# Filler products in TensorE's first gaps and another order of the work, in a four-layer transformer kernel on one core

### What is the reference?

```python
x = L0(x, cond, ctx)   # modulated LN, rotary self-attention (16 heads of 8) under a block mask, cross-attention to 77 tokens, MLP (gelu)
x = L1(x, cond, ctx)   # LN, one-head attention to 77 tokens, router over 3 experts, gated sum of expert MLPs
x = L2(x, ctx, cond)   # modulated LN on both sides, 16-head cross-attention, residual
x = L3(x, cond, ctx)   # modulated LN, 16-head self-attention, cross-attention, MLP (gelu)
```

### Which lines change?

It has three parts. In the set-up block, TensorE gets 24 products of `ones` with `ones` (fp32, 128x128 by 128x128, into `pv_banks[0]`), which wait for the memset of `ones` alone (a new semaphore `set_dve`). In the planner, a step that starts on TensorE before the first `pv` is planned, and to which the planner gives a gap of over 2 us on TensorE, is noted with int((gap - 1) / 0.22) fillers; TensorE issues as many of the same products ahead of the step. And the numbers in `EAGER`, `URGE`, `TABLE_KEPT`, `FAIR` and `CAP` are others, so the order is another. The fillers do not enter the planner's clock. No result reads what they write.

```diff
-TABLE_LOAD, TABLE_KEPT = 1.3, -143.9017
+WARM, WARM_FIRST = .22, 24
+TABLE_LOAD, TABLE_KEPT = 1.3, -155.5521
-EAGER = {"chain": 0.401623, "rows": 0.078331, "max": 0.046568, "exp": 0.072625, "pv": -0.094903, "tables": 0.309366}
-URGE = ((1.14777, 0.54963, 0.02607, -0.20371, 0.65226, 0.1905, -0.51354, -1.64901),
-        (0.83414, 0.38134, 0.10194, 0.02618, 0.33597, -0.23151, -1.24135, -2.54377),
-        (1.11704, 0.17833, 0.83493, -0.0091, 0.31672, -0.50394, -1.44288, -2.18922),
-        (0.5763, 0.15579, 0.53244, -0.03143, 0.08132, -0.7983, -1.56974, -2.08605))
+EAGER = {"chain": 0.402302, "rows": 0.079655, "max": 0.045613, "exp": 0.067963, "pv": -0.094917, "tables": 0.167988}
+URGE = ((1.48002, 0.56757, -0.01121, -0.28919, 0.53438, 0.18988, -0.51151, -1.49688),
+        (0.97799, 0.38382, 0.10515, -0.02824, 0.38603, -0.23263, -1.21641, -2.60751),
+        (1.24637, 0.14193, 0.34567, -0.09335, 0.31634, -0.49575, -1.47985, -2.30228),
+        (0.70002, 0.20004, 0.63052, -0.05311, 0.0799, -0.79808, -1.6158, -2.2991))
-FAIR, CAP = 0.0019057, 84.77266
+FAIR, CAP = 0.0018983, 75.05742
...
         now, later = self.start(item)
+        if STEPS[kind][0] == "pe" and not any(step[1] == "pv" for step in self.steps):
+            gap = now - self.free["pe"]
+            if gap > 2.:
+                self.fill[item] = int((gap - 1.) / WARM)
...
+            @block.tensor
+            def _(pe):
+                pe.wait_ge(set_dve, 1)
+                for _ in range(WARM_FIRST):
+                    pe.matmul(pv_banks[0][:, 0:P], ones[:, :], ones[:, :], start=True, stop=True)
...
-                dve.memset(ones[:, :], 1.0)
+                dve.memset(ones[:, :], 1.0).then_inc(set_dve, 1)
...
                     if "pe" in STEPS[step[1]]:
+                        for _ in range(FILL.get(step, 0)):
+                            pe.matmul(pv_banks[0][:, 0:P], ones[:, :], ones[:, :], start=True, stop=True)
                         parts[step[1]](step, step[0], *step[2:])
```

More of the change, by code:

```diff
@@ L250, in __init__ @@
         self.pv_banks, self.pv_bank, self.pv_after = [None] * PV_BANKS, {}, {}
+        self.fill = {}
     def holds(self, item):
@@ L486, in merge @@
                     raise RuntimeError("each sequence waits for the other")
-                return self.steps, (self.bank, self.bank_after), (self.pv_bank, self.pv_after)
+                return self.steps, (self.bank, self.bank_after), (self.pv_bank, self.pv_after), self.fill
             item = best[1].pop(0)
@@ L519, in plan @@
     return Order().merge(lists)
-PLAN, (BANK, BANK_AFTER), (PV_BANK, PV_AFTER) = plan()
+PLAN, (BANK, BANK_AFTER), (PV_BANK, PV_AFTER), FILL = plan()
 ORDER = {e: {} for e in ENGINES}
@@ L699, in build @@
         loaded_mods, loaded_setup, loaded_trig = [sem(f"loaded_mods{n}") for n in range(2)], sem("loaded_setup"), sem("loaded_trig")
-        set_act = sem("set_act")
+        set_act, set_dve = sem("set_act"), sem("set_dve")
         done = {e: sem(f"{e}_done") for e in ENGINES if e != "sp"}
```

### What did one profiled run look like?

The page is one execution under the profiler, slowest core; times in us unless marked ns, Lnnn a source line. Parts: engine busy times, 40 slices in busy tenths (PEclk is TensorE's granted clock), DMA queues, the critical chain, the costliest instruction groups (busy, mean ns, idle before and its releaser), DMA issues.

```text
span 971.8 us, 15418 instructions
## 1 busy us (share of the span) xinstructions
PE 909.4 (94%) x4959; PEld 396.5 (41%) x4986; DVE 704.0 (72%) x1933; ACT 550.3 (57%) x1033; POOL 147.1 (15%) x388
## 2 busy tenths in 40 slices
PE   3858999999999999999999999999899999999998
PEld 3523344334434345444444544434333334334443
DVE  5598958978887758643464667798599898886752
ACT  5023565465555566683437362377576676676773
POOL 1013200003000022210111120022001102021210
PEclk9877999999999999999999999999899999999999
DMA  8042131012311202000020224012422140004201
GB/s 312 29 134 66 54 110 29 18 42 75 86 59 49 60 3 69 3 8 1 1 66 7 66 91 111 7 56 80 103 66 60 46 115 24 3 3 135 81 3 33
DMA packets 66323, 57.49 MB, mean 59 GB/s; under 512 B 19407, under 2 KB 63427, under 8 KB 65988
## 3 DMA queue, kind: packets, MB, share of 16 engines
q1 hardware_dynamic: 64996, 54.73, 19.6%
q10 hardware_dynamic: 1248, 1.77, 0.5%
HBM read 31.01 MB, written 24.49 MB: 57 GB/s over the span
## 4 chain that ended last, share of the span: by engine, by line
PE 80%; DVE 12%; issue 3%; ACT 2%; DMA 1%; POOL 0%; SPq 0%; ACTq 0%; DVEq 0%
PE pv_bank L1540 15%; PE bank L1518 11%; PE bank L1495 10%; PE bank L1520 5%; PE bank L1522 4%; DVE bank L1271 3%; PE bank L1651 3%; PE bank L1646 3%; PE bank L1498 3%; PE bank L1633 3%; PE bank L1599 2%; PE bank L1600 2%; PE bank L1565 2%; PE bank L1506 2%; PE bank L1468 2%
## 5 line engine op out<-in xcount | busy, mean ns | idle before, releaser
L1019 ACT ACTIVATE pr<-bank 128x512 f32<-128x512 f32 (+1 forms) x704 | 371.3, 600 | 148.4 <-PE bank L1520 56.9
L1271 DVE CUSTOM_DVE_ANT_0 bank<-bank,mask_q 128x512 f32<-128x512 f32 x256 | 170.5, 718 | 24.6 <-PE bank L1495 23.3
L1274 DVE TENSOR_REDUCE mx<-bank 128x1 f32<-128x512 f32 x256 | 161.8, 684 | 32.9 <-PE bank L1495 32.3
L1518 PE MATMUL bank<-qs,ks 103*128 103x512 bf16 x512 | 178.6, 387 | 4.5 <-DMA qs<-mrow 2.3
L1495 PE MATMUL bank<-ks,qs 97*128 97x512 bf16 x512 | 166.2, 394 | 10.0 <-issue 7.5
L1540 PE MATMUL pv_bank<-pr,va 128*32 128x512 f32 x1024 | 137.3, 608 | 0.2
L1276 DVE TENSOR_REDUCE mx<-bank 128x4 f32<-128x308 f32 x192 | 81.5, 469 | 19.1 <-PE bank L1498 18.3
L915 POOL CAST mp<-mx 128x16 bf16<-128x16 f32 x80 | 16.4, 205 | 516.0 <-DVE mx L1271 203.5
L1518 PEld LDWEIGHTS bank<-qs,ks 103*128 103x128 bf16 x512 | 46.5, 98 | 117.3 <-ACT pr L1019 39.5
L1520 PE MATMUL bank<-mask_k,identb 128*128 128x512 bf16 x229 | 87.6, 383 | 0.0
L1495 PEld LDWEIGHTS bank<-ks,qs 97*128 97x128 bf16 x512 | 47.3, 99 | 98.8 <-issue 29.6
(11 more groups left out here) (219 smaller groups left out, 1186.8 us busy)
## 6 DMA issues: line engine op xcount, KB each, us to landing
qs<-q_parts SPq DMA_DIRECT2D x40, 384.0 KB, 4.6
q_parts<-xn SPq DMA_DIRECT2D x20, 384.0 KB, 2.6
ks<-k_parts SPq DMA_DIRECT2D x64, 96.0 KB, 2.6
q_parts<-xn SPq DMA_DIRECT2D x20, 256.0 KB, 2.2
k_parts<-u SPq DMA_DIRECT2D x8, 384.0 KB, 2.4
q_parts<-u SPq DMA_DIRECT2D x20, 128.0 KB, 2.1
qs<-mrow SPq DMA_DIRECT2D x160, 6.0 KB
late<-late_w SPq DMA_DIRECT2D x1, 2432.0 KB, 13.0
```

Of the source, the lines that this page charges most:

```text
L1019: act.activation(pr[0:K, 4 * (group % NSLOT) + t % 4, :], bank(k)[0:K, :], ACT.Exp, scale=SCALE).then_inc(act_done, 1)
L1271: dve.tensor_tensor_reduce(b[:, :], b[:, :], mask_q[:, qb, :], 1.0, -3e38, ALU.add, ALU.max, dst[:, qb, g, e:e + 1]).then_inc(dve_done, 1)
L1274: dve.tensor_reduce(dst[:, qb, g, e:e + 1], b[:, :], AX.X, ALU.max).then_inc(dve_done, 1)
L1518: ins = pe.matmul(b[:, :], ks[s][0:ROWS, e, g, kb * P:(kb + 1) * P], qs[s][0:ROWS, g, :], start=True, stop=(a != 0))
```

### How fast was the old version?

| | |
|---|---|
| median of 3 runs | 969.55 us (968.15 to 973.97) |
| the profiled execution, its own time | 973.68 us |
| its span in the profile | 971.8 us |
| mean granted TensorE clock, share of full | 0.973 |
| TensorE busy | 909.4 us, 94% |
| VectorE busy | 704.0 us, 72% |
| ScalarE busy | 550.3 us, 57% |

### What was predicted before the run?

The prediction took TensorE as the bound nearly everywhere, with idle and low-clock losses in the head. Its terms, 0 + 0 - 0.5 - 5 = -5.5 us, took the median from 969.55 to 964.0 us, range 954.5 to 974.

### Faster or slower?

The kernel now needs 0.51% less time.

| | before | after |
|---|---|---|
| median, 20 runs each on the same chip | 972.44 us (967.51 to 977.61) | 967.71 us (961.86 to 970.37) |
| ratio | | 0.9949, 95% interval 0.9934 to 0.9964 |
| the profiled execution, span | 971.8 us | 968.4 us |

The change makes the kernel 0.51% faster, 5.0 us of 972. The forecast was 5.5 us faster. The forecast time itself, 964.0 us, was 3.7 us under the 967.7 measured, and most of that is the starting point: it was worked out from the median of three runs of before, 969.55 us, and 20 runs give 972.44. Taking the profiled executions alone the difference is 3.4 us; the one of after is near the slow end of its own runs.

A forecast was written before the change was run, and what follows sets the result against it.

The forecast's parts named there:

- The total: Whole kernel: fillers and new order together -5.5 us, median 969.55 to 964.0 us.
- The first filler, 0 us: Set-up block: 24 products delay nothing, but a 3.4 us stop before `mods` lets the clock fall; 0 us.
- The other end, -3.5 us: Alternative for the set-up filler: `mods` runs at 124 ns an instruction, 4.7 us in all, for -3.5 us.
- The filler ahead of the first `ln_t`, net 0: Head: 22 fillers take 7.4 us, `ln_t` 2.5 us late, repaid by 2.4 us from faster `ln_t` and `rope`.
- The later fillers, -0.5: Later head: 6, 19, 4 and 4 fillers; the 19 keep the clock up, small delays elsewhere; sum -0.5 us.
- The new order, -5: Body: a little over one fewer long TensorE stop, at 3.8 us a stop; -5 us.
- What would show it: Signs: slow `mods` after a stop, clock low at 35 to 45 us, first `exp` near 81.6, less idle behind 97 us.
- my own marks: Wrong if the first `exp` moves over 5 us or the body over 10; `exp` under 77 us marks another case.
- the first rival: Head: fillers hold the clock up from the start; -14 us with the order, 955.5 us; chance 0.16.
- The rival with the clock up from the start: Head: fillers keep the clock high, `mods` -3.5 us; -14 us with the order, 955.5 us; chance 0.16.

The follow-up runs named there:

- no_first: The changed kernel without the 24 products of the set-up block, the 19 and 29 other fillers kept; ratio to the kernel before 0.9954.
- fill_only: The kernel before with its old order and planner numbers, plus fillers by the new rule (24, then 22, 6, 19, 4 and 4); ratio 0.9985.
- keep_19: The changed kernel with only the 19 fillers ahead of the first mask transpose; ratio to the kernel before 0.9974.
- order_only: The changed kernel with its new order but no filler at all; ratio to the kernel before 1.0032.
- combined: The changed kernel with 38 set-up products, 14 fillers for 19, four among `anchors_`, one ahead of each early maximum, 9 in two gaps; ratio to before 0.9946.
- max_fill: The changed kernel plus one filler ahead of each `max` and `max_t` before the first `exp`; ratio to the kernel before 0.9938.
- long_gaps: The changed kernel plus one filler ahead of each early `max` and `max_t`, but 9 in each of two real gaps; ratio to before 0.9944.
- keep_29: The changed kernel with only the 29 fillers ahead of the second `ln_t`; ratio to the kernel before 1.0006.
- narrow: The changed kernel without the 24 set-up products, its 19 and 29 fillers narrowed from 128 columns to 4; ratio to the kernel before 1.0033.

### Why was the prediction right, and where its steps were wrong?

**The total** (-5.5 us forecast, -5.0 measured) is right, its division is wrong, so the agreement of the sum is largely luck: neither part alone made the kernel measurably faster, and the term that carried the forecast, -5 for the order, came out at +3.1 alone.

**The first filler, 0 us**: right in size, and in after for the reason given. `mods` takes 8.24 us behind a stop of 3.53 us (3.4 forecast), and `no_first` is no slower. In three of the six traces with the 24 products, though, the filler ran longer and `mods` gained 0.7 to 1.3 us. The other end, -3.5 us for a warm `mods`, was too much: with its stop closed it gained 1.9 us (6.31), because the clock fell again during it.

**The filler ahead of the first `ln_t`, net 0**: right for the order that it was worked out on. `fill_only` has 22 fillers in 7.80 us (forecast 7.4), `ln_t` 2.6 us late (2.5), and the mask transposes behind the ropes at +0.3 us. It was the wrong order to work it out on. I treated fillers and order as two terms of a sum, and each depends on the other: what a filler gives back is the wide work that stands behind it before the clock would have risen by itself, and the new order put the mask transposes and the bias products there. This term failed with the new order: 0 forecast, where `keep_19` shows 4.06 us in the head (5.6 us in the ratios, 1.0032 against 0.9974).

**The later fillers, -0.5**: worked out on the old order (6, 19, 4 and 4), and there the reading failed. The prediction had the products from 61.92 to 66.1 us at full speed behind the 19; it overlooked that TensorE stops 2.65 us just before them, and in `fill_only` the stop (2.74 us) is still there and they run at 1.2 GHz (`rope` 1.91 us a pair). The head came out 2.9 us late, not early. In the new order the 29 ahead of the second `ln_t` are worth 0.7 us alone in the head, which agrees in size with -0.5 by chance.

**The new order, -5**: wrong as a term of its own. Alone it measured +3.1 us, and with fillers in both, -3.5 us. The mechanism named, fewer long stops in the body, did not happen: the earlier trace rows shows three stops of over 1.9 us, and after has four (one of them, at 170.46 us, the new order's own), of 2.13 us at 170.46, 3.07 us at 586.36, 1.91 us at 684.83 and 2.02 us at 908.90 us:

```profile
586.36 1.44 PE L1507 MATMUL bank<-ks,qs 97*128 97x512 bf16 x3 [3.07 <-issue]
...
684.83 1.01 PE L1507 MATMUL bank<-ks,qs 97*128 97x512 bf16 x2 [1.91 <-issue]
```

The gain is in the head, where by the planner's own clock the first `pv` moves from 75.2 to 69.8 us (5.4 us, though the plan's end moves by only 4.1, from 939.5 to 935.5). On the chip it moved by 5.4 us, from 88.08 to 82.66, with fillers, and by 1.4 us without them (`order_only`); behind it the new order is slower, as above. I took the stops from the body's trace because they were the largest there, though the head had 34.8 us of idle, more than all the body, and the largest shifts of the urgencies are in the first phase.

**What would show it.** The clock low again behind 35 us: it fell at 36.2 us, as told. Wrong by my own marks: the first `exp` moved 6.0 us, where over 5 was to count against me and a first `exp` under 77 us was the mark of the first rival, and the idle time behind 97 us did not fall.

**The rival with the clock up from the start** (-14 us) fell: even `combined`, which starts `mods` at 2.4 GHz and has its first `exp` 10 us ahead of the earlier trace rows, is 5.2 us faster than before, not 14.

### What carries over to other kernels?

Filler pays by the slow wide work queued right behind it, so it has to be costed together with the order, and a planner that charges one speed for TensorE promises gains (here 4.1 us) that the chip only gives if the clock is up: the same order measured +3.1 us without filler and -3.5 us with it, and part of that difference lies in stops behind the head. Fill with wide products; in these traces narrow ones kept the engine busy and lost the clock. And when two edits come together, run each alone before believing the split: the sum was right here and both terms were wrong.

### What did the runs show of the hardware?

Much of the spread of one kernel's runs goes with the clock, but not in every kernel. Over the 20 runs of after, the time at 1.2 GHz (twice the missing share of the mean granted clock, times the span) goes from 44.2 to 58.1 us, correlates with the span at 0.84, and each microsecond of it goes with 0.48 us of span, near the half that a halved clock costs. Over the 35 runs of before in each group the correlation is 0.88 to 0.94 (0.41 to 0.49 us), and over 11 or 12 runs of `max_fill`, `long_gaps` and `fill_only` 0.92 to 0.97 (0.35 to 0.49 us). But over the 12 runs of `order_only` it is 0.38 and in `keep_29` and `narrow` it is nil (0.01 and -0.02), though their spans spread by 6 to 11 us. What spreads those is open.

Kernels with the same order had two to four stops of over 1.5 us behind 97 us in their one profiled execution (`no_first` two, after four), and the 5.2 us between the spans of those two profiles, 968.4 and 963.2 us, are 0.6 us of head and for the rest these stops and the slow work behind them. So a difference of a few microseconds between two profiles of this kernel is within what one kernel does from run to run, and only the medians carry the verdicts above.
